# Multiplications of a tile of ones on TensorE in front of each stage and in the first steps of the attentions

### What does this kernel compute?

```python
x = x + _L0_xattn_ref(_layernorm(x), ctx_768, ...)                 # 16 heads of 8
x = x + _L0_ffn_ref(_layernorm(x), ...)                            # 8 experts, one for each token, gelu
x = x + _L1_xattn_ref(_layernorm(x), ctx_768, ...)                 # one head of 128
x = x + _L1_ffn_ref(_layernorm(x), ...)                            # 15 experts (top 3) and a shared one, relu
x = x + _L2_xattn_ref(_layernorm(x), ctx_768, mask_BxS_bk0, ...)   # 16 heads of 8, masked
x = x + _L2_ffn_ref(_layernorm(x), ...)                            # causal self-attention, then 8 gated experts
x = x + _L3_xattn_ref(_layernorm(x), ctx_768, ...)                 # 8 heads of 64
x = x + _L3_ffn_ref(_layernorm(x), ...)                            # 8 experts, linear
```

### Which lines change?

`spin` multiplies the tile of ones by itself, repeated to 512 columns, into a PSUM bank that the pipeline doesn't hold at that moment; nobody reads the result. It is called in front of each stage, before and after TensorE's waits for that stage, in the first steps of each attention between its parts (14, 12, 6 or 12 matmuls a step), between the first parts of f1, and in f0 and f2 between the end of the scatter and the first block. The tile of ones is now the first thing VectorE fills.

```diff
@@ -181,7 +181,7 @@
         zeroed, zeroed_last, bf_ready = sem("zeroed"), sem("zeroed_last"), sem("bf_ready")
         lgD, located = sb("lgD", [T, 2, RING, 16]), sb("located", [T, RING, 16])
         squares, ssq = sb("squares", [T, D]), sb("ssq", [T, 2, RING])
-        N_BF = 3
+        N_BF = 2
         ones = sb("ones", [T, T])
         minus_ones = sb("minus_ones", [T, T], F32R)
         hT4 = sb("hT4", [D, 2, RING * T])
@@ -240,6 +240,14 @@
         TP = [PS[:, 4, :], PS[:, 5, :]]
         FR, OB = PS[:, 6, :], PS[:, 7, :]
 
+        ones_ready = sem("ones_ready")
+
+        def spin(e, bank, n):
+
+            for _ in range(n):
+                e.matmul(PS[:, bank, :], ones_b[:, :], ones_b[:, :].unsqueeze(1).broadcast_to([T, 4, T]),
+                         start=True, stop=True)
+
         x_dram = a["x"].rearrange("(g s) t d -> t g s d", s=RING)
         out_dram = out.rearrange("(g s) t d -> t g s d", s=RING)
         ctx_dram = a["ctxT"].rearrange("(g s) c t -> c g s t", s=RING)
@@ -522,14 +530,25 @@
                 m.then_inc(s_out, 1)
 
             def tensor(e):
+                if kind == "cross":
+                    e.wait_ge(ones_ready, 1)
+                    spin(e, 0, 34)
+                else:
+                    spin(e, 0, 20)
                 before(e)
                 e.wait_ge(s_pad, at(s_pad, n_pad))
                 e.wait_ge(sem(p + "weights"), 16 * n_loads[p[:2]])
                 e.wait_ge(consts_ready, N_CONSTS)
+                spin(e, 0, 8)
                 if post:
                     e.wait_ge(bf_ready, N_BF)
+
+                def fill(t, n):
+
+                    if t <= L + 2:
+                        spin(e, 3 if t < L + 2 else 7, n)
                 if causal:
-                    for item in unrolled(last):
+                    for t, item in enumerate(unrolled(last)):
                         if it := item(L):
                             pe_turn(e, it)
                         if it := item(L + 2):
@@ -548,8 +567,10 @@
                             pe_values(e, it, 1)
                         if post:
                             pe_post_turn(e, item)
+                        fill(t, 5)
                         if it := item(F):
                             pe_hT(e, it)
+                        fill(t, 4)
                         if it := item(L):
                             pe_scores(e, it, 1)
                         if it := item(G):
@@ -571,18 +593,21 @@
                             pe_post_route(e, item)
                         if it := item(L + 3):
                             pe_values(e, it, 0)
+                        fill(t, 3)
                         if it := item(L):
                             pe_scores(e, it, 0)
                         if post:
                             pe_post_turn(e, item)
                         if it := item(F):
                             pe_hT(e, it)
+                        fill(t, 4)
                         if it := item(L + 2):
                             pe_scoresT(e, it, 0)
                         if it := item(L + 3):
                             pe_values(e, it, 1)
                         if it := item(F):
                             pe_qkv(e, it)
+                        fill(t, 5)
                         if it := item(O):
                             pe_out(e, it)
                         if it := item(L):
@@ -1080,12 +1105,16 @@
                     if due(it.n):
                         e.wait_ge(s_done, at(s_done, it.n))
                     e.matmul(OB[:, 0:T], pT1[:, it.s, :], v1[:, it.s, :], start=True, stop=True).then_inc(s_av, 1)
+                spin(e, 0, 20)
                 before(e)
                 e.wait_ge(sem(p + "weights"), 16 * n_loads[p[:2]])
                 e.wait_ge(consts_ready, N_CONSTS)
-                for item in unrolled(5 + lead):
+                spin(e, 0, 20)
+                for t, item in enumerate(unrolled(5 + lead)):
                     if it := item(5 + lead):
                         pe_values(it)
+                    if t < 5 + lead:
+                        spin(e, 7, 6)
                     if it := item(2 + lead):
                         pe_qkv(it)
                     if it := item(4 + lead):
@@ -1345,13 +1374,15 @@
                         m = e.matmul(OB[:, 0:D], oT8[:, it.s % 2, t * T:(t + 1) * T], w[p + "wo"][:, t, :],
                                      start=(t == 0), stop=(t == 3))
                     m.then_inc(s_out, 1)
+                spin(e, 0, 20)
                 before(e)
                 e.wait_ge(sem(p + "weights"), 16 * n_loads[p[:2]])
                 e.wait_ge(consts_ready, N_CONSTS)
                 e.wait_ge(s_pad, at(s_pad, 2))
+                spin(e, 0, 30)
                 if post:
                     e.wait_ge(bf_ready, N_BF)
-                for item in unrolled(last):
+                for t, item in enumerate(unrolled(last)):
                     if post:
                         pe_post_route(item)
                     if it := item(5 + lead):
@@ -1364,8 +1395,12 @@
                         pe_scores(it)
                     if post:
                         pe_post_turn(item)
+                    if t < 3 + lead:
+                        spin(e, 3, 6)
                     if it := item(1 + lead):
                         pe_hT(it)
+                    if t < 3 + lead:
+                        spin(e, 3, 6)
                     if it := item(4 + lead):
                         pe_values(it, 1)
                     if it := item(3 + lead):
@@ -1673,8 +1708,11 @@
                     m.then_inc(s_loc, 1)
 
                 def prologue():
+                    spin(e, 0, 8)
                     prep(0, 0)
+                    spin(e, 0, 8)
                     logits(0, 0)
+                    spin(e, 0, 10)
                     if kind == "linear":
                         positions(0)
 
@@ -2208,6 +2247,9 @@
                     e.wait_ge(s_sel, at(s_sel, GROUPS))
                     e.matmul(CNT[:, 0:E], ones_b[:, :], selc[:, GROUPS % 2, RING, 0:E], start=True, stop=True)\
                      .then_inc(s_cnt, 1)
+                    for b in range(HR):
+                        e.wait_ge(s_scat[b], at(s_scat[b], 16 * RING * GROUPS // HR))
+                    spin(e, 0, 18)
                 for t in range(J + 2):
                     if t < J:
                         T_(t)
@@ -2675,6 +2717,7 @@
 
         @block.vector
         def _(e):
+            e.memset(ones_b[:], 1.0).then_inc(ones_ready, 1)
             e.memset(neg_half[:], -0.5).then_inc(consts_ready, 1)
             e.memset(vx[:], 0.0).then_inc(consts_ready, 1)
             e.memset(ones[:], 1.0).then_inc(consts_ready, 1)
@@ -2690,7 +2733,6 @@
                 e.tensor_copy(dst[:].rearrange("p (j t) -> p j t", j=4),
                               causal_in[:, i, :].unsqueeze(1).broadcast_to([T, 4, T])).then_inc(consts_ready, 1)
             e.tensor_scalar(half_bgate[:], w["b2_bgate"][:], 0.5, None, ALU.mult).then_inc(consts_ready, 1)
-            e.memset(ones_b[:], 1.0).then_inc(bf_ready, 1)
             e.tensor_copy(earlier_b[:], earlier[:]).then_inc(bf_ready, 1)
             e.tensor_copy(region[:], regions[:, 0, :]).then_inc(bf_ready, 1)
             for p in phases:
```

### What did one profiled run look like?

The page is one execution under the profiler, slowest core; times in us unless marked ns, Lnnn a source line. Parts: engine busy times, 40 slices in busy tenths (PEclk is TensorE's granted clock), DMA queues, the critical chain, the costliest instruction groups (busy, mean ns, idle before and its releaser), DMA issues. The chain is left out here.

```text
span 1828.9 us, 37607 instructions
## 1 busy us (share of the span) xinstructions
PE 1480.1 (81%) x11614; PEld 1149.2 (63%) x11614; DVE 1300.8 (71%) x4152; ACT 975.6 (53%) x2017; POOL 855.7 (47%) x1432
## 2 busy tenths in 40 slices
PE   5999948966998998888885888888666999999830
PEld 3666638955777777555553555555466898888630
DVE  4999952267877776688875888888555688887522
ACT  2888835556343333577772877788433444444310
POOL 2456653375100000233325777898545555665426
PEclk9999978989899999699995999999878899999975
DMA  6777126611000000000000000000075000000043
GB/s 209 239 259 249 42 68 207 184 49 37 1 2 1 1 1 1 7 9 9 9 3 1 1 2 1 6 9 7 23 208 174 14 14 14 20 21 18 25 141 89
DMA packets 60977, 108.56 MB, mean 59 GB/s; under 512 B 11716, under 2 KB 49749, under 8 KB 59989
## 3 DMA queue, kind: packets, MB, share of 16 engines
q1 hardware_dynamic: 54644, 93.67, 16.3%
q0 software_dynamic: 6144, 12.60, 2.3%
HBM read 89.72 MB, written 52.17 MB: 78 GB/s over the span
## 5 line engine op out<-in xcount | busy, mean ns | idle before, releaser
L717 DVE TENSOR_REDUCE parts<-PS 128x8 fp32r<-128x1024 f32 x192 | 234.2, 1220 | 42.8 <-PE PS L463 38.7
L955 ACT ACTIVATE P<-PS 128x1024 f32<-128x1024 f32 x192 | 198.3, 1033 | 67.3 <-PE PS L478 67.2
L932 ACT CAST qS<-PS 32x512 fp32r<-32x512 f32 x384 | 220.9, 575 | 8.3 <-PE PS L430 4.9
L1799 DVE SCALAR_TENSOR_TENSOR X<-PS,wt,X 128x128 f32 (+1 forms) x480 | 134.5, 344 | 46.2 <-PE PS L1642 39.9
L1931 ACT ACTIVATE P<-PS,w_f_b 128x512 f32<-128x512 f32 x128 | 88.0, 687 | 143.1 <-PE PS L1623 141.3
L279 POOL TENSOR_TENSOR ve<-mv,eps_t 128x1 f32<-128x1 f32 x160 | 31.7, 198 | 265.2 <-DVE mv L275 262.5
L1642 PEld LDWEIGHTS PS<-w_f_w,P 128*128 128x128 f32 x1024 | 129.6, 192 | 39.9 <-issue 28.0
L1642 PE MATMUL PS<-w_f_w,P 128*128 128x128 f32 x1024 | 141.5, 282 | 13.8 <-DVE X L1799 12.0
L430 PE MATMUL PS<-ident_r,parts 128*128 128x128 f32 x768 | 126.7, 293 | 30.2 <-issue 25.8
L478 PE MATMUL PS<-qS,kS 128*128 128x512 f32 x384 | 147.2, 438 | 1.0 <-ACT P L955 0.8
L430 PEld LDWEIGHTS PS<-ident_r,parts 128*128 128x128 f32 x768 | 105.8, 201 | 54.4 <-issue 43.2
(11 more groups left out here) (303 smaller groups left out, 4283.7 us busy)
## 6 DMA issues: line engine op xcount, KB each, us to landing
P<-in_f_blob SPq DMA_DIRECT2D x12, 578.0 KB
Y<-in_f_blob SPq DMA_DIRECT2D x11, 578.0 KB
ctxT<-in_ctxT SPq DMA_DIRECT2D x128, 48.0 KB
tok<-hs SPq DMA_DIRECT2D x46, 128.0 KB, 3.1
hs<-yo SPq DMA_DIRECT2D x46, 128.0 KB, 4.0
P<-in_f_blob SPq DMA_DIRECT2D x12, 450.0 KB
Y<-in_f_blob SPq DMA_DIRECT2D x11, 450.0 KB
w_f_w<-in_f_w SPq DMA_DIRECT2D x2, 1024.0 KB, 5.6
```

What stands on the lines that cost most here:

```text
L717: e.tensor_reduce(parts[:, it.s, 0, 8 * half:8 * half + 8, 3, 0], S_ps[:, :, :].rearrange("p i (j t) -> p (i j) t", t=T), AXX, ALU.max)\
L932: m = e.copy(qS[r, it.s % 2, :, j, :], TP[0][r, :].rearrange("p (g t) -> p g t", g=4))
L955: e.activation(P[:, it.s % 2, 8 * half:8 * half + 8, :].rearrange("p h t -> p (h t)"), ST_ps[:, :, :].rearrange("p j n -> p (j n)"), ACT.E ...
L1799: m = e.scalar_tensor_tensor(out=X_s, in0=rows, scalar=wt[:, b, s, x:x + 1], in1=X_s, op0=ALU.mult, op1=ALU.add)
```

### How long did it take before?

| | |
|---|---|
| median of 3 runs | 1831.16 us (1830.19 to 1835.32) |
| span of the profiled execution | 1828.9 us, 37607 instructions |
| TensorE busy (matmul) | 1480.1 us, 81% |
| VectorE, ScalarE, GpSimd busy | 1300.8, 975.6, 855.7 us |
| mean granted clock of TensorE | 0.924 |
| mean of a turning matmul of line 430, all 768 | 293 ns |
| the same at 20 to 45 us, and at 790 to 815 us | 424 ns, and 282 ns |
| starts of two 256-column matmuls of f0 in a row (lines 2185, 2186) | 284.27 and 284.48 us |
| last matmul of f0 (line 2202) and first of a1 | within 360 to 370 us, and within 370 to 380 us |
| last block of matmuls of f2, and first matmul of a3 (line 1264) | 1402.86 us, and 1417.80 us after 13.78 us idle |
| idle time of TensorE before the first block of f0, and the wait's end | 18.71 us, released at 280.92 us by the load of the tokens |

### Did it help?

The kernel now needs 1.2% more time.

The changed kernel took 1854.51 us (median of 4 runs, 1853.39 to 1857.69) beside 1830.68 us for the kernel before on the same chip: a ratio of 1.0116, 95% interval 1.0098 to 1.0133. It is slower by 1.2%, some 21 us by the ratio and 23.8 us by the medians. The profiled execution spans 1851.6 us against 1828.9 us.

A forecast was written before the change was run, and what follows sets the result against it. It took TensorE, at granted clock 0.50 after each seam, to bound the fills; 24 us won less 5 us lost made 19 us, giving 1812 us, 8 times in 10 between 1797 and 1829 us.

The forecast's parts named there:

- 24 us won by the clock: Over all stages: 18 us from a0, a2 and b2, 2 us each from single-head attention and f1, 2 us from a3.
- 5 us lost in front of the stages: Ahead of a0 and a2: a few multiplications don't fit the idle time, only 4.37 us there; minus 5 us.
- The clock in the fills: Fills of a0, a2 and b2: at full clock four or five slow steps give back about 6 us in each, 18 us.
- a step of the fill at 6.2 us: Steps of the fill, 7.6 us long before: taken as 6.2 us at full clock with 14 multiplications added.
- The fills of the single-head attention and of a3: Single-head attention gives 2 us; a3, where TensorE is full from its second step on, gives 2 us.
- The 2 us for f1: In f1: the change gives 2 us.
- f0 and f2: There 18 multiplications run past the token load; the 2 to 3 us lost equal what the blocks win: zero.
- The way to the other side: Clock doesn't stay up between bursts: a dozen slow steps grow 3.5 us each, 42 us, near 1873 us; slower at all: 0.09.
- The time of one multiplication: Each added multiplication of 512 columns takes an estimated 0.21 us at full clock.

### Why was the prediction wrong?

The prediction said 1812 us, in a range of 1797 to 1829 us, as the sum of 24 us won by the clock and 5 us lost in front of the stages. Measured were 1854.5 us, ratio 1.0116.

- **Main cause of the outcome, and the step that failed.** The prediction said that the multiplications ahead of a stage lie in idle time, "except a few", for 5 us. They cost 30.9 us, since TensorE works in order and the first transpose of an attention stands behind them: 4.4 us in a0 (2.6 and 2.7 us in two other traces with the same multiplications), 2.8 in a1, 4.9 in a2, 7.1 in b2 and 11.8 in a3. With those of b2 and a3 alone left out, 13.5 us came back (ratio 1.0042 in place of 1.0116), and with those of all five attentions left out the kernel took as long as the kernel before (ratio 1.0002). Two things were overlooked. The loop also issues its multiplications in the steps that come before the first transpose and hold no work, so a3 has 80 and not 50, and b2 61 and not 28. And the 13.78 us of idle time in front of a3 can't be used as a whole: 60 of the 80 stand behind a wait for GpSimd that ends only 3.2 us before `h` is written. They run from 1428.82 to 1444.4 us, and `h` lay ready from 1432.2 us on.
- **The clock in the fills: right in kind, too large in size.** The prediction gave 6 us each to a0, a2 and b2. The fills of a0 and a2 won 2.9 and 4.8 us, and a turning matmul in the fill of a2 fell from 421 to 282 ns. The sum took a step of the fill at 6.2 us. With the clock at 1.00 throughout, the steps of a2 took 7.10, 7.17, 7.21 and 6.45 us in place of 7.60, 7.59, 9.48 and 7.18, though they hold 12 multiplications and not 14. The fill of b2 lost 1.0 us. In the kernel before, TensorE was busy only 2.94 and 5.06 of 10 us there from 970 to 990 us, at half clock: it waits for a chain of VectorE and GpSimd with a power of 3.54 us in it. Where the clock is low all the same, the multiplications add to TensorE's queue: five took 2.31 us at 994.51 us. That b2 loses for this reason is read from the trace and wasn't tried by itself. With the multiplications ahead cut to the idle time, the clock of this fill was 0.97, 0.84 and 0.84 from 970 to 1000 us in place of 0.50, and the fill still lost 0.3 us. Without any multiplications in its working steps it lost 2.6 us, at a clock of 0.50 from 1000 to 1030 us.
- **The fills of the single-head attention and of a3: right.** 2 us each were forecast, 1.7 and 2.0 us measured. The 2 us for f1 weren't there: it ended 0.15 us further behind than it began.
- **f0 and f2: half right.** The prediction called them even. f0 came out 1.3 us ahead, f2 2.6 us behind. The first block of f2 starts 2.8 us late. The kernel before started it 3.4 us after the loads of the tokens were issued, the changed one 5.0 us after, behind 18 multiplications that took 5.7 us: 1.6 of the 2.8 us. The rest was lost before the loads were issued, and no run shows by what.
- **A term that the prediction lacked.** In the last steps of b2, 2.7 us were lost where the clock fell some 12 us earlier in the work than before. No run shows why it fell.
- **The way to the other side was the wrong one.** The prediction saw the danger in a clock that would not stay up, for 1873 us. The clock did stay up in a0, a1, a2 and a3, and the danger was the plain length of the multiplications. With those in the working steps taken out and those ahead of the first transposes kept, the kernel was slower still (ratio 1.0167), so the ones in the steps paid for themselves.
- **What the change is worth where it fits.** With the multiplications ahead of the first transposes cut to the idle time, from 299 to 148 (and those ahead of f0 and f2 from 18 to 8), the kernel took 0.9964 of the time before (0.9949 to 0.9979), 1826.9 us.

The time of one multiplication was judged well: the 43 in front of a2 start 0.216 us apart (727.90 to 737.19 us). The Trainium skill, in "TensorE: Matmul & The Clock Gate", section "Back-to-back issue gap", gives N / 2.4 + 2.5 ns for an isolated gap at full clock, which makes an estimate of 215.8 ns for 512 columns, and the trace agrees.

### What carries over to other kernels?

Filler work in an engine that runs in order is free only up to the moment at which its next real input is ready, counted from the last wait in front of the filler, not from the last real instruction. Count all that is queued there, those in the empty steps of a software pipeline too, times its duration (here 0.216 us at full clock, and 0.35 us on average in front of b2, where the clock was in part at half), and set it against the gap between that wait and the write of the input. Filler inside the working steps of a fill can win (4.8 us in a2) where the engine bounds these steps. In b2, where others seem to bound them, it never won.

### What did the runs show of the hardware?

- A burst ahead of a fill did not keep the clock up through it. With 43 multiplications directly ahead of a2's first transpose and none in its steps, the clock was 0.85 from 740 to 750 us and 0.50 for the next 20 us, while TensorE was busy 8.16 and 9.26 of 10 us with small matmuls and short waits. It fell at 747.0 us, and TensorE's longest idle stretch between the first transpose (742.21 us) and that moment was 1.08 us. This is one execution, 8 us slower than the median of its kernel. With 12 multiplications more in each step it was 1.00 throughout. With these 12 a step and none ahead, it was 0.50 at the first transpose (727.05 us) and 1.00 from 732 us on.
- The granted clock of the kernel before reads 1.00 in the first 44 us, and the same turning matmul took 424 ns there, as at clock 0.50 (421 ns). The Trainium skill, in "TensorE: Matmul & The Clock Gate", section "Seeing it yourself", warns that such records of the clock can't be fully trusted one by one, and this trace agrees: the duration of a known matmul tells more.
- Near the end of b2 the clock fell at the same place of the work in all five kernels with multiplications (12 us earlier in the work than in the kernel before), whether they were 5 us ahead or 23 us behind. The stretch cost 1.2 to 2.7 us. No run isolates why.
